# The sum over i of each head in three in-place additions

### What does this kernel compute?

```python
# first layer (the second one is of the same form, with other operands)
kv = vr[:, :, :, None, :] * x2r[:, :, None, :, :]          # 8 x 8 pairs (i, j) of each of 16 heads
y = causal_convolution(kv, k) + kv * skip                  # along l, 256 long
out = jnp.einsum('bhijl,bhil->bhjl', y, x1r)               # times the query, summed over i
```

### Which lines change?

The reduction over i of a head (8 terms, strided) is replaced by three additions on VectorE: the upper half of i is added to the lower half in place in Z (512 elements a partition), then the same with 256, and the last, of 128, writes OT. Each of the second and third waits for the one before it by a new semaphore. The order of the sums against the multiplications stays.

```diff
+        s_fold = [sem(f"folded{a}") for a in range(2)]
...
                 def sums(h, u):
+                    z = pairs(Z[:, u, :])
                     dve.wait_ge(s_z[a], h + 1)
-                    dve.tensor_reduce(head(OT, h), pairs(Z[:, u, :]).rearrange("p a i j -> p a j i"), AX.X,
-                                      ALU.add).then_inc(s_red[a], 1)
+                    dve.tensor_tensor(z[:, :, 0:4, :], z[:, :, 0:4, :], z[:, :, 4:8, :], ALU.add
+                                      ).then_inc(s_fold[a], 1)
+                    dve.wait_ge(s_fold[a], 2 * h + 1)
+                    dve.tensor_tensor(z[:, :, 0:2, :], z[:, :, 0:2, :], z[:, :, 2:4, :], ALU.add
+                                      ).then_inc(s_fold[a], 1)
+                    dve.wait_ge(s_fold[a], 2 * h + 2)
+                    dve.tensor_tensor(head(OT, h), z[:, :, 0, :], z[:, :, 1, :], ALU.add
+                                      ).then_inc(s_red[a], 1)
```

### Where does the old version spend its time?

One profiled execution on the slowest core, in us unless ns is written; L12 is line 12 of the kernel. 1 busy time (PEld: TensorE's weight loads), 2 busy tenths in 40 slices (PEclk: granted clock), 3 DMA queues, 4 the chain that ended last, 5 costly groups with the idle time before them and its releaser, 6 DMA issues.

```text
span 533.5 us, 6828 instructions
## 1 busy us (share of the span) xinstructions
PE 486.8 (91%) x1928; PEld 332.7 (62%) x1934; DVE 342.9 (64%) x484; ACT 168.0 (31%) x324; POOL 186.1 (35%) x203
## 2 busy tenths in 40 slices
PE   5949996989999889948899999999999999999995
PEld 2513333444566344316677888888888888888884
DVE  3789998432222559996857666566666666665655
ACT  3400002412332130104734434444444334344432
POOL 4547603181112797605303223223132232232220
PEclk9979999998999999997999999999999999999999
DMA  7468500021232302410063443343343433533412
GB/s 223 141 205 274 196 10 1 1 98 50 89 100 77 109 15 52 102 39 0 6 149 92 121 138 111 95 138 91 115 135 77 132 118 88 138 107 100 138 39 80
DMA packets 29404, 53.20 MB, mean 100 GB/s; under 512 B 4173, under 2 KB 17517, under 8 KB 29390
## 3 DMA queue, kind: packets, MB, share of 16 engines
q1 hardware_dynamic: 19776, 38.94, 25.9%
q10 hardware_dynamic: 8126, 10.03, 5.8%
q0 software_dynamic: 1488, 4.07, 2.2%
HBM read 46.70 MB, written 6.32 MB: 99 GB/s over the span
## 4 chain that ended last, share of the span: by engine, by line
PE 65%; DVE 15%; issue 7%; POOL 3%; DMA 2%; ACT 2%; DVEq 0%; POOLq 0%; ACTq 0%
PE PS L1359 16%; PE PS L1360 16%; PE PS L1361 16%; PE PS L1272 5%; DVE Z L814 5%; DVE OT L819 3%; PE PS L1290 2%; PE PS L1167 2%; PE PS L1168 2%; PE PS L1169 1%; POOL xsort L468 1%; DVE X L801 1%; POOL XS L491 1%; DVE stt L761 1%; DVE X L844 1%
## 5 line engine op out<-in xcount | busy, mean ns | idle before, releaser
L505 POOL TENSOR_TENSOR WL<-WR,WH 128x512 fp32r<-128x512 f32 x64 | 70.5, 1103 | 196.0 <-ACT WH L663 195.9
L1359 PE MATMUL PS<-XH,WH 128*128 128x512 f32 x256 | 99.8, 390 | 0.0
L1360 PE MATMUL PS<-XL,WH 128*128 128x512 f32 x256 | 99.6, 389 | 0.0
L1361 PE MATMUL PS<-XH,WL 128*128 128x512 f32 x256 | 99.6, 389 | 0.0
L698 ACT ACTIVATE HI<-TK 128x512 fp32r<-128x512 f32 x64 | 40.4, 632 | 111.3 <-DVE TK L1032 109.3
L1032 DVE TENSOR_TENSOR TK<-SI,WB 128x512 f32<-128x512 f32 x64 | 70.9, 1110 | 6.4
L1037 DVE TENSOR_TENSOR LO<-TK,HI 128x512 fp32r<-128x512 f32 x64 | 44.4, 694 | 46.1 <-ACT HI L698 45.8
L1026 DVE TENSOR_TENSOR SI<-SI,PS 128x512 f32<-128x512 f32 x64 | 44.0, 688 | 44.9 <-ACT SI L691 43.1
L819 DVE TENSOR_REDUCE OT<-Z 128x128 f32<-128x1024 f32 (+1 forms) x32 | 63.9, 2004 | 0.1
L1359 PEld LDWEIGHTS PS<-XH,WH 128*128 128x128 f32 x256 | 48.0, 188 | 10.2 <-POOL WL L505 0.3
L1361 PEld LDWEIGHTS PS<-XH,WL 128*128 128x128 f32 x256 | 48.1, 188 | 10.1
(11 more groups left out here) (155 smaller groups left out, 611.2 us busy)
## 6 DMA issues: line engine op xcount, KB each, us to landing
WB<-wtok SPq DMA_DIRECT2D x64, 256.0 KB, 4.3
WR<-w SPq DMA_DIRECT2D x32, 384.0 KB, 3.1
GU<-gu ACTq DMA_DIRECT2D x8, 512.0 KB, 6.0
TW<-kp SPq DMA_DIRECT2D x16, 128.0 KB, 5.5
DN<-dn ACTq DMA_DIRECT2D x8, 256.0 KB, 6.3
TW<-kp1d SPq DMA_DIRECT2D x16, 128.0 KB, 2.9
xsort<-zero ACTq DMA_DIRECT2D x1, 1920.0 KB, 9.9
XB<-xsort SPq DMA_DIRECT2D x15, 128.0 KB, 2.1
```

The lines of the kernel that those rows point to most:

```text
L505: pool.tensor_tensor(WL[:, u, w], WR[:, u, w], WH[:, u, w].bitcast(F32), ALU.subtract).then_inc(s_wl[part], 1)
L1359: pe.matmul(dst, high, xh, start=start, stop=False)
L1360: pe.matmul(dst, high, xl, start=False, stop=False)
L1361: return pe.matmul(dst, low, xh, start=False, stop=stop)
```

### What were the times without the change?

| | |
|---|---|
| time, median of 3 runs | 537.62 us (537.36 to 541.45) |
| span of the profiled execution | 533.5 us |
| PE busy | 486.8 us (91%) |
| DVE busy | 342.9 us (64%) |
| POOL busy | 186.1 us (35%) |
| first mixer's heads on DVE | 34.5 to 84.9 us |
| second mixer's heads on DVE | 192.9 to 241.9 us |
| chain that ended last, by engine | PE 65%, DVE 15%, issue 7%, POOL 3% |

### What happened to the run time?

New time over old: 1.019, so slower.

The changed kernel takes 547.69 us (median of 4 runs, 546.16 to 549.6), the kernel before 537.49 us in the same comparison. The ratio is 1.019, with a 95% interval of 1.015 to 1.024: slower by about 10 us.

A forecast was written before the change was run, and what follows sets the result against it. VectorE was taken as the bound of both head-summing stages, TensorE close behind. Heads beside GpSimd's products add 8 us, those after it save 5.5, in sum about +2: 539.0 us, range 530 to 547.

The forecast's parts named there:

- The bound: In the two stages where heads are summed, VectorE sets the time, 3.05 us a head, 32 heads; TensorE is close behind.
- The undisturbed cost: VectorE's three additions a head: 694 ns for 512 elements, 0.43 us for 256, 0.30 for 128, 1.42 in sum.
- the 12 heads that were to gain 5.5 us: Heads summed after GpSimd is through, in both stages: each gains about 0.45 us, -5.5 in all.
- The forecast head: An undisturbed head on VectorE, with additions and two waits in place of the reduction: about 2.6 us, from 3.05.
- +8 and -5.5: 20 heads beside GpSimd's products lose about 0.4 us each, +8; the 12 after gain about 0.45 each, -5.5; sum about +2.
- The mechanism: VectorE additions reading both operands from SBUF collide with GpSimd's products, 1.96 us of each head, for roughly 10 heads a stage.
- The step that failed: While GpSimd's products run, a head takes 3.2 to 3.6 us; 20 heads lose about 0.4 us each, +8.
- its row of an addition that took 1.61 us instead of 0.69: Cited VectorE operation with two SBUF inputs meeting a GpSimd one: 1.61 us, not about 0.69, ending 0.55 us after GpSimd's.
- the two waits of a head: In each head on VectorE, two waits of the additions on their own results: some 0.05 us more.
- The slow case: In the summed heads, every addition waits for a whole GpSimd product: about 548 us; no separate chance given.

### Why was the prediction wrong?

**The main cause of the outcome.** An addition of VectorE that reads both operands from SBUF stood still while a product of GpSimd that had begun before it was running, and the long one of 512 elements ended about 0.55 us after it. In the nine heads that each mixer sums beside GpSimd's work that made a head 4.0 us instead of 3.05. With all but the first four products of each mixer cut to one element and the additions kept, the kernel took 520.65 us; with the same cut and the reduction kept, 531.83. With the products running and the second operand read from PSUM in the first mixer, that mixer's heads fell from 56.2 to 45.2 us. Against the reduction, the same additions thus gain 11.2 us without products beside them, and lose 10 with them.

The prediction said 539.0 us with a range of 530 to 547, no change within 1% as the likeliest; measured were 547.69 and a ratio of 1.019, just past the range.

- *The bound.* That VectorE sets the time of both mixers and that most of a change of its time a head goes to the end was right: the heads grew by 14.2 us, and the span by 10.9.
- *The undisturbed cost.* 0.69, 0.43 and 0.30 us were estimated, 0.68, 0.42 and 0.29 measured. A head of 2.6 us was forecast behind the products and 2.51 measured; the 12 heads that were to gain 5.5 us gained, as the five last ones of each mixer, 5.9. The forecast head was a little off its own terms: 3.05 less the reduction's 2.01 plus 1.47 for the additions and waits is 2.51, what was measured. Its sum was too: +8 and -5.5 make +2.5, some 540 us and not 539.
- *The mechanism.* That two SBUF operands would collide with GpSimd's products was forecast and holds. The Trainium skill, "SBUF — State Buffer", section "Who interferes with whom", says that a VectorE instruction with two SBUF inputs contends with a GpSimd instruction that reads SBUF, and that with at most one SBUF input, outside certain fast modes, it doesn't. The runs agree: with the second operand in PSUM no addition of 512 elements took more than 686 ns beside the products. It also says "Issue order, not op shape, decides who blocks", which the changed kernel's addition at 69.61 us shows: it began 0.08 us ahead of a product, was not held, and the product took 2.41 us instead of 1.95.
- *The step that failed* is the size of the collision: "a head at 3.2 to 3.6 us: 20 heads lose about 0.4 us each, +8". Measured were 3.1 to 5.0 us, 4.0 in the mean, and +20 us with the starts of the mixers. The prediction gave no working for 3.2 to 3.6 us; over its undisturbed 2.6 they leave 0.6 to 1.0 us of waiting a head, much as in its row of an addition that took 1.61 us instead of 0.69 beside a GpSimd operation of 1.29. Measured were 1.5 us over the undisturbed 2.51. A product lasts 1.95 us and not 1.29, and the collision isn't left to chance: it comes in nearly every head, as the changed kernel's times show. TensorE's next convolution waits for a multiplication, GpSimd's next product for that convolution, so that a product starts 4.3 us after a multiplication (57.04 to 61.36), just ahead of the first addition behind the next multiplication (61.82), which finds it just begun. Product 1.95, the rest of the blocked addition 0.55, the two other additions and their waits 0.87 us, and the next multiplication could start: 4.32 + 1.95 + 0.55 + 0.87 = 7.69 us, for two heads, 3.85 each. Two heads took 7.75 us from the multiplication at 49.29 and again from that at 52.92, 8.27 from 57.04, where the loop's idle 0.57 us came on top, and 7.80 from 60.67; the five heads from 49.29 to 68.47 us took 3.84 each. Each head made later by the wait makes the next product later as well, and so the additions can't slip out of its way.
- *Terms that were missing.* The second mixer's first sum fell into products that ran without a pause: head 2 started 7.4 us after the mixer's first multiplication and not 4.2. The prediction priced all heads beside the products alike. And the two waits of a head, put at 0.05 us, cost more in the heads that run in loops: with the products cut these took 2.70 to 2.85 us and not 2.51. How much of that the changed kernel pays beside the products was not isolated.
- *What was given back.* 3.4 us of the 14.2 came back in code that didn't change, 2.7 of them between the mixers. There TensorE's granted clock had dropped to 0.50 in the execution profiled before and stayed at 1.00 in the one after, and a group of eight matrix products took 5.39 us at the one and 3.69 at the other: 1.7 of the 2.7 us are the clock. The rest stays open.
- *The slow case* of the prediction, about 548 us with each addition waiting for a whole product, hit the time by luck, and not the way: beside the products it was mostly the first addition that waited, and the other two went through behind it.

### What carries over to other kernels?

An operation that is shorter by its own row can be longer in its place: the three additions are 1.4 us against a reduction of 2.0, and make a head 4.0 us instead of 3.05 beside GpSimd, because they read two SBUF operands where the reduction reads one. Before such a change, look at what GpSimd does at that time and whether its start hangs on the engine that would be held up; if it does, work the cycle through from start to start instead of taking a mean overlap. The trade need not be made for all heads alike: with the additions only in the five heads of each mixer that GpSimd no longer accompanies, the kernel took 528.80 us, 1.2% less than the kernel before, which took 535.61 beside it.

### What did the runs show of the hardware that was not expected?

- A blocked addition of 512 elements ended 0.55 us after the product, and not its whole 0.68 us after it. One of 256 elements (70.33 us) ended 0.29 us after the product, against 0.42 alone, and one of 128 (43.29 us) 0.14 after, against 0.29 alone. Each time 0.13 to 0.15 us of the addition's time had passed while it waited.
- With chained additions in a loop, and the products cut, VectorE stood idle 0.60 us at the entry of the first mixer's loop, 0.57 between its two passes and 0.30 between those of the second mixer, and about 0.1 us more ahead of the third addition in each head. That makes the four heads of the first pass 2.85 us each and those of the others 2.70 to 2.78, against 2.51 outside a loop. The idle times also appear where the second operand is read from PSUM (0.62 and 0.58 us), and not in the kernel before, where VectorE has no gap between heads. What the engine does in them was not tried; over the 16 heads in loops, heads of 2.51 us would save some 4 us.
- The kernel before already paid for the same collision once: its eight residual updates ahead of the first mixer take 10.1 us beside six products, and 6.79 us where two of these are cut.
